# Token and embedding normalisations moved to other engines, and GpSimd's order of work changed, in a fused attention and soft mixture-of-experts kernel

### Which function is being tuned?

```python
# x (16, 112, 256), ctx (16, 375, 256); 8 heads of 64; 16 experts of 64 slots, hidden width 512
def block(x, ctx):
    xn = (x - mean(x)) / sqrt(var(x) + 1e-5)                # token norm, over the last axis
    q, k, v = split(xn @ Wq), split(ctx @ Wk), split(ctx @ Wv)
    x = x + merge(softmax(q @ k.T / 8) @ v) @ Wo + bo
    h = layernorm(layernorm(x), norm_g, norm_b)
    se = layernorm(slot_embeds, slot_g, slot_b) * scale     # embedding norm, 1024 x 256
    logits = einsum("bnd,esd->bnes", h, se)
    dispatch, combine = softmax(logits, tokens), softmax(logits, all slots)
    slots = einsum("bnd,bnes->besd", h, dispatch)
    gate = gelu(slots @ Wg + bg)
    out = (gate * (slots @ Wu + bu)) @ Wd + bd              # one set of weights for each expert
    return x + einsum("bns,bso->bno", combine, out)
```

### Which lines change?

The token norm moves from VectorE to ScalarE, as x * rstd + (-mean * rstd), for which GpSimd makes the second factor. The token statistics become VectorE's first work, and GpSimd's power for them its first. The embedding norm moves from VectorE to GpSimd in one piece, with the embedding variance ahead of the second context's split on VectorE. In GpSimd's list the subtraction of expert 0's gate weights goes ahead of the first routing power, and that of its down weights ahead of the second; the subtraction of expert 1's gate weights stays behind the second split of the routing input.

```diff
+        def norm_x():                                   # ScalarE
+            act.wait_ge(s_x_in, 16)
+            act.wait_ge(s_x_mm, B)
+            for b in range(B):
+                act.activation(xn[:, b, :], x_in[:, b, :], ACT.Identity, scale=rstd[0:N, b:b + 1],
+                               bias=minus_mean[0:N, b:b + 1]).then_inc(s_xn, 1)
...
         weight_hi(WK, slice(PIECE // 2, PIECE))
+        norm_x()
         weight_hi(WQ)
...
-        def norm_x():                                   # VectorE
-            dve.wait_ge(s_x_rs, 1)
-            for b in range(B):
-                dve.tensor_scalar(xn[:, b, :], x_in[:, b, :], meanvar[0:N, b, 0:1], rstd[0:N, b:b + 1],
-                                  ALU.subtract, ALU.mult).then_inc(s_xn, 1)
...
-        def norm_embeddings(tiles):
-            dve.wait_ge(s_se_pow, 1)
-            for t in tiles:
-                dve.tensor_scalar(se_in[:, t, :], se_in[:, t, :], se_mv[:, t, 0:1], se_rstd[:, t:t + 1],
-                                  ALU.subtract, ALU.mult).then_inc(s_se_n, 1)
...
+        statistics_x()
         context_lo(0)
         weight_lo(WK, slice(PIECE // 2, PIECE))
-        statistics_x()
-        norm_x()
...
         embedding_statistics(range(5, 8))
+        embedding_variance()
         context_lo(1)
         values_lo(0, 0)
-        embedding_variance()
         values_lo(0, 1)
...
-        norm_embeddings(range(0, 2))
...
-        norm_embeddings(range(2, 4))
...
-        norm_embeddings(range(4, 8))
         values_lo(1, 0)
         embeddings_full(0)
...
         def one_over_std_x():                           # GpSimd
             pool.wait_ge(s_x_ve, 1)
             pool.tensor_tensor(rstd[0:N, :], veps[0:N, :], minus_half[0:N, 0:B], ALU.pow).then_inc(s_x_rs, 1)
+            pool.wait_ge(s_x_rs, 1)
+            for b in range(B):
+                pool.tensor_scalar(minus_mean[0:N, b:b + 1], meanvar[0:N, b, 0:1], rstd[0:N, b:b + 1], -1.0,
+                                   ALU.mult, ALU.mult).then_inc(s_x_mm, 1)
...
         def one_over_std_embeddings():
             pool.wait_ge(s_se_step, 2 * ST + 1)
             pool.tensor_tensor(se_rstd[:], se_veps[:], minus_half[:], ALU.pow).then_inc(s_se_pow, 1)
+            pool.wait_ge(s_se_pow, 1)
+            for t in range(ST):
+                pool.tensor_scalar(se_in[:, t, :], se_in[:, t, :], se_mv[:, t, 0:1], se_rstd[:, t:t + 1],
+                                   ALU.subtract, ALU.mult).then_inc(s_se_n, 1)
...
         pool.wait_ge(s_const, 1)
+        one_over_std_x()
         weight_lo(WK, slice(0, PIECE // 2))
-        one_over_std_x()
         weight_lo(WQ)
         weight_lo(WV)
         split_biases()
+        scale_gain()
         one_over_std_embeddings()
-        scale_gain()
...
         normalise_probs(1, 2)
+        expert_lo(0, GATE)
         one_over_std(0)
-        expert_lo(0, GATE)
         split_x2(0)
         expert_lo(0, UP)
+        expert_lo(0, DOWN)
         one_over_std(1)
-        expert_lo(0, DOWN)
         split_x2(1)
         expert_lo(1, GATE)
```

More of the change, by code:

```diff
@@ L173, in build @@
     veps, rstd = sb("veps", [P, 2]), sb("rstd", [P, 2])
+    minus_mean = sb("minus_mean_over_std", [P, 2])
     neg_rowmax, comb_sum, comb_inv = sb("neg_rowmax", [N, 1]), sb("comb_sum", [N, 1]), sb("comb_inv", [N, 1])
@@ L193, in build @@
     s_x_st, s_x_mv, s_x_ve, s_x_rs = sem("x_stats"), sem("x_meanvar"), sem("x_veps"), sem("x_rstd")
+    s_x_mm = sem("x_minus_mean_over_std")
     s_st, s_mv, s_ve, s_rs = sem("out_stats"), sem("out_meanvar"), sem("out_veps"), sem("out_rstd")
```

### What did one profiled run look like?

The page is one execution under the profiler, slowest core; times in us unless marked ns, Lnnn a source line. Parts: engine busy times, 40 slices in busy tenths (PEclk is TensorE's granted clock), DMA queues, the critical chain, the costliest instruction groups (busy, mean ns, idle before and its releaser), DMA issues.

```text
span 229.5 us, 3688 instructions; the slowest of 8 cores (219.6 to 229.5 us)
## 1 busy us (share of the span) xinstructions
PE 192.9 (84%) x1000; PEld 151.2 (66%) x1000; DVE 153.8 (67%) x250; ACT 135.0 (59%) x260; POOL 103.0 (45%) x76
## 2 busy tenths in 40 slices
PE   3165799968987678889988959999999999999961
PEld 2154787747877665656765736877787778777751
DVE  0058569999857847889539558885777767776332
ACT  0072246673779336487987477575777687786321
POOL 2029803465550558203755419614664545456200
PEclk9999999996799959998899995599999999999997
DMA  6967710000000800000192998998677767600001
GB/s 152 242 206 206 228 51 1 1 1 3 0 0 4 264 11 0 1 3 0 58 277 89 272 294 287 266 334 291 218 272 243 242 220 258 235 0 0 0 3 40
DMA packets 21543, 30.27 MB, mean 132 GB/s; under 512 B 1722, under 2 KB 12250, under 8 KB 21524
## 3 DMA queue, kind: packets, MB, share of 16 engines
q1 hardware_dynamic: 21252, 29.51, 41.2%
q10 hardware_dynamic: 272, 0.52, 0.8%
HBM read 29.80 MB, written 0.23 MB: 131 GB/s over the span
## 4 chain that ended last, share of the span: by engine, by line
PE 61%; DVE 12%; issue 10%; DMA 8%; ACT 7%; POOL 1%; ACTq 0%; DVEq 0%; SPq 0%; POOLq 0%
PE banks L381 17%; PE banks L383 14%; PE banks L382 14%; PE banks L635 5%; DMA shared<-in_ctx 4%; DMA weights_raw<-in_L_ffn_Wg 4%; PE banks L647 3%; PE banks L480 2%; DVE weights_lo L958 2%; DVE keys_values_lo L958 2%; PE banks L439 2%; ACT weights_hi L715 1%; PE banks L561 1%; ACT keys_values_hi L715 1%; ACT weights_raw L794 1%
## 5 line engine op out<-in xcount | busy, mean ns | idle before, releaser
L1361 POOL TENSOR_TENSOR weights_lo<-weights_raw,weights_hi 128x1024 fp32r<-128x1024 f32 x22 | 66.4, 3021 | 44.9 <-ACT weights_hi L715 44.9
L715 ACT ACTIVATE weights_hi<-weights_raw 128x1024 fp32r<-128x1024 f32 (+1 forms) x53 | 53.3, 1036 | 6.7 <-DMA weights_raw<-in_L_ffn_Wg 5.8
L958 DVE TENSOR_TENSOR keys_values_lo<-banks,keys_values_hi 64x256 fp32r<-64x256 f32 (+4 forms) x60 | 30.6, 520 | 24.0 <-ACT keys_values_hi L715 23.2
L715 ACT ACTIVATE keys_values_hi<-banks 64x256 fp32r<-64x256 f32 (+4 forms) x60 | 26.8, 459 | 31.9 <-PE banks L383 29.3
L958 DVE TENSOR_TENSOR weights_lo<-weights_raw,weights_hi 128x1024 fp32r<-128x1024 f32 (+1 forms) x27 | 37.8, 1403 | 3.1 <-ACT weights_hi L715 3.1
L381 PE MATMUL banks<-weights_hi,slots_hi 128*128 128x512 f32 x64 | 29.9, 467 | 0.0
L383 PE MATMUL banks<-weights_hi,slots_lo 128*128 128x512 f32 x64 | 26.5, 414 | 0.0
L381 PE MATMUL banks<-weights_hi,keys_values_hi 128*128 128x256 f32 (+1 forms) x76 | 22.2, 292 | 5.1 <-DVE keys_values_lo L958 4.6
L382 PE MATMUL banks<-weights_lo,slots_hi 128*128 128x512 f32 x64 | 26.3, 411 | 0.0
L715 ACT ACTIVATE weights_hi<-banks 125x448 fp32r<-125x448 f32 (+4 forms) x29 | 14.0, 495 | 18.9 <-PE banks L420 5.3
L383 PE MATMUL banks<-weights_hi,keys_values_lo 128*128 128x256 f32 (+1 forms) x76 | 21.9, 288 | 0.0
(11 more groups left out here) (156 smaller groups left out, 393.4 us busy)
## 6 DMA issues: line engine op xcount, KB each, us to landing
weights_raw<-in_L_ffn_Wg SPq DMA_DIRECT2D x16, 512.0 KB, 6.0
weights_raw<-in_L_ffn_Wu SPq DMA_DIRECT2D x16, 512.0 KB, 6.7
weights_raw<-in_L_ffn_Wd SPq DMA_DIRECT2D x16, 512.0 KB, 5.7
weights_raw<-in_L_ffn_slot_embeds SPq DMA_DIRECT2D x1, 1024.0 KB, 13.7
weights_raw<-in_L_xattn_Wk ACTq DMA_DIRECT2D x1, 512.0 KB, 9.1
weights_raw<-in_L_xattn_Wq SPq DMA_DIRECT2D x1, 512.0 KB, 10.9
weights_raw<-in_L_xattn_Wv SPq DMA_DIRECT2D x1, 512.0 KB, 12.0
weights_raw<-in_L_xattn_Wo SPq DMA_DIRECT2D x1, 512.0 KB, 6.3
```

The costliest lines, as they stand in the source:

```text
L715: return act.activation(dst, src, ACT.Copy, **kw)
L958: return dve.tensor_tensor(dst, src, raw(hi), ALU.subtract)
L1361: pool.tensor_tensor(w_lo[:, at, :], wraw[:, at, :], raw(w_hi[:, at, :]), ALU.subtract).then_inc(s_ws_lo_pool[piece], 1)
```

### How fast was the old version?

| quantity | value |
|---|---|
| median time | 230.5 us (229.1 and 231.9) |
| profiled execution's own time | 231.14 us |
| its span on the slowest core | 229.5 us |
| TensorE (PE) busy | 192.9 us, 84% |
| VectorE (DVE) busy | 153.8 us, 67% |
| ScalarE (ACT) busy | 135.0 us, 59% |
| GpSimd (POOL) busy | 103.0 us, 45% |
| granted clock, 8 cores | 0.909 to 0.940 |

### Faster or slower?

Faster: a run takes 3.6% less time than it did.

The change makes the kernel faster: 222.7 us, the median of 12 runs, against 230.83 us for the kernel before (10 runs). The ratio is 0.9635, with a 95% interval of 0.9584 to 0.9686. The forecast was 221.3 us, with a range of 217.5 to 226.0 us. The profiled execution took 223.09 us. Every kernel here runs in one of two states, and a ratio compares only runs in the faster one, with runs of the kernel before taken beside them, while a median is over all runs, so that a ratio is not the quotient of two medians.

A forecast was written before the change was run, and what follows sets the result against it. The prediction took TensorE to wait for VectorE, and VectorE to be held by GpSimd. Gains of 3.9 + 2.5 + 3.4 = 9.8 us, less 0.6, gave 230.5 - 9.2 = 221.3 us, range 217.5 to 226.0 us.

The forecast's parts named there:

- The front: Token norm before TensorE's token transposes: on ScalarE it no longer waits for GpSimd's two weight subtractions; minus 3.9 us.
- The embeddings: Last four embedding tiles in attention: GpSimd takes all eight in an estimated 3.5 us while idle; minus 2.5 us.
- The embedding variance and small waits: Variance now ahead of the second context's split on VectorE, and small new waits: plus 0.6 us.
- The routing: Two routing-input operations on VectorE no longer run beside expert subtractions: about 1.6 and 1.8 us, minus 3.4 us in all.
- The feared way to no gain: Attention absorbs the front's gain and the second power comes 2.4 us late: about 227.5 us; chance of within 2%, 0.11.
- The collision of the dispatch normalisation with expert 1's gate subtraction: Later in the routing, VectorE's dispatch normalisation beside GpSimd's subtraction: probably stays; no size given.
- the gains reach the end: Expert stage, weight loads included, starts from the routing's end, so the gains of 9.8 us should reach the end.

### Why was the prediction right in its sum and wrong in one of its steps?

**The main cause.** The change is faster because short operations of VectorE no longer wait for long subtractions of GpSimd at three places where TensorE waits for VectorE: the token norm at the front and the two routing inputs. The front is the largest. With the token norm left on VectorE, and only GpSimd's subtractions held back until it was done, its two instructions took 0.74 us instead of 5.72 us and the kernel 226.62 us (ratio 0.9821), with a projection stage 5.9 us shorter; with the token part of the change alone it was 6.4 us shorter, and the kernel took 225.5 us (0.9772). GpSimd's new order in the routing stage alone shortened that stage by 4.0 us, and its two routing inputs from 2.42 and 2.33 us to 0.48 us each (its ratio, 0.9872 with an interval of 0.9679 to 1.0066, would not show this by itself). The whole change is 5.8 us shorter in the projections, 4.3 us shorter in the routing and 1.9 us longer in the attention.

The Trainium skill describes such a wait in SBUF — State Buffer, section "Who interferes with whom": a VectorE instruction in a two-port mode and a GpSimd instruction contend for a port pair, and the one that issues first has it for the whole instruction. The 5.72 us beside GpSimd and 0.74 us without agree; that the norm's instructions run in such a mode is shown by no run here. In length the traces differ from "whole instruction": one VectorE instruction of the changed kernel took 5.68 us and outlasted six of GpSimd's, and the measurement decides.

**The front, predicted at minus 3.9 us: right in mechanism, too small.** The prediction had the token norm wait no longer for GpSimd's two weight subtractions, and counted TensorE's idle time before the token transposes, 3.91 us on the slowest core. That idle time did go. But it differs by core, from 3.91 to 5.70 us, with a mean of 4.7 us: the slowest core has the smallest. In the means over the eight cores of the profiled executions the step from the first key projection to those transposes fell from 8.0 to 3.3 us, which is this 4.7 us. The prediction also left out the clock: in the changed kernel TensorE gets its faster clock back earlier. Core 0, the stretches 20 to 25 and 25 to 30 us, before (columns: stretch, length, busy time of TensorE, its weight loads, VectorE, ScalarE and GpSimd, granted clock, DMA share, GB/s):

```profile
20.00:25.00 5.00, 1.49 (x7) 1.52 (x8) 3.82 (x3) 0.41 (x1) 4.67 (x4) 0.50 0.85 173
25.00:30.00 5.00, 5.00 (x33) 4.97 (x32) 2.10 (x5) 2.37 (x7) 2.02 (x1) 0.80 0.79 283
```

and after:

```profile
20.00:25.00 5.00, 5.00 (x41) 4.87 (x40) 3.26 (x9) 2.52 (x6) 4.68 (x4) 1.00 0.73 175
25.00:30.00 5.00, 4.87 (x24) 3.33 (x23) 4.89 (x19) 2.41 (x5) 2.27 (x4) 1.00 0.77 276
```

The granted clock was 0.50 (1.2 GHz) in the first stretch before, and 1.00 (2.4 GHz) in the same stretch after. On this core it had fallen in both kernels at about 17 us, after TensorE had been idle for 2.1 us up to the first key projection: the matmuls of 376 columns then started every 0.31 us instead of every 0.17 us. In the changed kernel TensorE worked on without a hole, and they were back at 0.17 us from 20.0 us on. In the kernel before it stood idle from 18.5 to 23.5 us, and they were back only from 27.1 us on. (On the slowest core of the kernel before the records show a granted clock of 1.00 from 15 to 30 us, although its matmuls start every 0.31 us as well; that is why core 0 is shown.) The last two key projections with the transposes of the tokens took 4.2 us before and 3.1 us after, on the mean. Together: 4.7 + 1.1 = 5.8 us, of which the prediction had 3.9.

One of its readings was loose. The norm's pair of instructions did not end with the two subtractions, at 23.07 us, but at 24.26 us. The first ended at 23.22 us, and the second took 1.12 us beside GpSimd's next instruction, a rounding. Durations in ns of the two (least, median, most), and the rounding:

```profile
L973 DVE TENSOR_SCALAR shared<-shared,meanvar,rstd x2: 1119/2901/4683, 18.5 to 23.1; 112x256 f32<-112x256 f32 x2
...
23.02 1.09 POOL L1372 CAST weights_hi<-weights_raw 32x1024 fp32r<-32x1024 f32 x1
```

**The embeddings, predicted at minus 2.5 us: wrong in sign. This is the step that failed.** The prediction said that GpSimd could take all eight tiles in an estimated 3.5 us, in idle time ahead of the first probabilities. In the changed kernel 3.5 us would have fitted: GpSimd began at 32.45 us, and VectorE's first inverse for the probabilities was there at 36.97 us. But the eight tiles took 9.65 us, 1.22 us each. The prediction gave no working for its 3.5 us, 0.44 us for a tile; it lies near the rate of GpSimd's scalings of the probabilities, which multiply (0.594 us for 375 elements, by which 256 would take an estimated 0.41 us). On GpSimd the pass with a subtraction is the slow one: in two separate passes the subtracting one took 1.146 us and the multiplying one 0.480 us. So GpSimd began on the probabilities only at 42.08 us, late, and its scalings, Wo's subtraction and the first embedding split stood in one unbroken row up to 49.05 us. VectorE's scaling of the last two heads fell into that row: its wait at the embeddings (4.48 us) was gone, and one of 6.00 us had come in its place. TensorE then stood idle for 4.05 us, where the longest hole of this stage had been 2.5 us before; both figures are the same on all eight cores within 0.05 us. Its idle time in the stage grew from 5.3 to 6.5 us in the mean.

Half clock behind the hole is nothing new, but there is more of it: in the mean over the cores it was granted for 5.5 us of this stage before and for 8.1 us after. On the slowest core of the changed kernel it lasted from 47.9 to 61.5 us, into the attended values, whose matmuls started every 0.21 us there, and every 0.11 us before the change. So it was on two of the eight cores, and these took 39.5 us for the stage; on the other six the clock was back in time, and they took 37.9 us. The stretch 50 to 60 us on the slowest core, before (columns as above), TensorE's hole and two matmuls of the attended values (start, us):

```profile
50.00:60.00 10.00, 7.71 (x38) 6.82 (x38) 8.95 (x16) 4.27 (x8) 4.01 (x4) 0.66 0.01 2
...
52.13 0.63 PE L403 MATMUL banks<-ident,weights_raw 128*128 128x128 f32 x4 [2.51 <-DVE shared L1014]
...
61.84 0.27 PE L381 MATMUL banks<-weights_hi,keys_values_hi 125*128 125x224 f32 x1
61.95 0.27 PE L382 MATMUL banks<-weights_lo,keys_values_hi 125*128 125x224 f32 x1
```

and the stretch and two such matmuls after:

```profile
50.00:60.00 10.00, 9.50 (x43) 8.64 (x43) 8.07 (x14) 5.59 (x13) 6.02 (x7) 0.50 0.01 2
...
58.27 0.41 PE L384 MATMUL banks<-weights_lo,keys_values_hi 125*128 125x224 f32 x1
58.49 0.41 PE L385 MATMUL banks<-weights_hi,keys_values_lo 125*128 125x224 f32 x1
```

With the embedding part put back, everything else as changed, the attention stage was 1.5 us shorter (1.0 us against the six cores without the longer half clock), with no overlap between the cores of the two, and the kernel took 220.14 us. By its run times alone (0.9559, 0.9314 to 0.9804) that kernel isn't parted from the changed one (0.9635). That most of the harm lies in the row, and not in the late start, is shown by one added wait: with GpSimd held at Wo until VectorE was through, GpSimd's norm took 9.66 us, as long as in the changed kernel, the pair took 2.46 us, the attention stage was 1.2 us shorter, and the kernel had the ratio 0.9510 (0.9449 to 0.9570). Not all went: TensorE then waited 2.23 us a little later.

**The embedding variance and small waits, predicted at plus 0.6 us: open.** The prediction charged this for the variance ahead of the second context's split. The projection stage was 31.8 us in the changed kernel and 31.2 us with the embedding part put back. The difference has the size, but the cores of one execution have a standard deviation of 1.2 to 1.3 us there.

**The routing, predicted at minus 3.4 us (1.6 and 1.8): right, a little low.** The prediction had the two short operations that make the routing input no longer meet a subtraction of expert weights. Measured were 4.3 us in the change and 4.0 us with the new order alone. From the first residual to the second the step fell from 9.7 to 7.7 us, which answers to the 1.6 us, and from the second residual to the first inverse of the combine sums from 22.3 to 20.5 us, which answers to the 1.8 us. Another 0.6 us, between the two inverses of the combine sums, was in no term, and its cause stays open. The feared way to no gain, that the second power would come late behind two subtractions, did not come about: VectorE waited 0.73 us for it before and after. The collision of the dispatch normalisation with expert 1's gate subtraction was expected to stay; on the slowest core it did not (0.62 us after, 1.52 us before), in the run with the new order alone it did (1.38 us).

**That the gains reach the end: right.** The expert stage was 112.2 us before and 111.4 us after, within its spread, so what the earlier stages gave was kept.

**The sum.** Forecast were minus 9.2 us; the medians moved by 230.83 - 222.7 = 8.1 us. Errors cancelled: the front gave 1.9 us more than stated, the routing 0.9 us more, and the embeddings missed by 4.0 us (minus 2.5 forecast, plus 1.5 measured in the attention stage against the kernel with that part put back). That the total came so near is in part luck.

### What carries over to other kernels?

Where VectorE's operation takes several times what the same form takes elsewhere in the trace, look at what GpSimd has beside it: the cure may be one wait or another order on GpSimd, and here that gave nearly all that moving the work to ScalarE gave (5.9 of 6.4 us). Before work is moved to GpSimd, cost it by a row of the same operations there and not only of the same size. Then ask which of VectorE's short operations will now meet GpSimd's busy stretch, since freeing VectorE at one place can bring it into the same wait at the next.

### What did the runs show that was not expected?

- VectorE's wait does not end with the GpSimd instruction that it met. In the changed kernel it outlasted the rest of the probabilities, a subtraction of 2.35 us and one of 1.26 us, all without a gap, and ended 0.54 us after the last (49.59 against 49.05 us). Nearly all of the 6.00 us is the first of the two instructions, of 5.68 us; the second took 0.40 us. With a gap put in behind the probabilities the pair ended after 2.46 us. But a gap is not always needed: in the kernel before, the first instruction of the token norm ended 0.15 us after GpSimd's two subtractions (23.22 against 23.07 us), although GpSimd's rounding had followed them without a gap. What lets VectorE in is open. Durations in ns of VectorE's four scalings of this kind in the changed kernel (least, median, most):

```profile
L1053 DVE TENSOR_SCALAR weights_raw<-weights_raw,inv_sum x4: 402/413/5677, 43.6 to 67.8; 112x375 f32<-112x375 f32 x4
```

A part of the chain of work that ended last, in order of time, shows the row as what held the path (start, us, what):

```profile
43.79 1.73 POOL weights_raw L1398 x3
45.52 2.31 POOL weights_lo L1364
47.83 1.23 POOL slots_lo L1392
...
49.22 0.29 issue
49.51 0.68 DVE combine_lo L968
```

- On GpSimd a tile of 128x256 took 0.480 us to multiply by one scalar and by 1.0, 1.146 us to subtract one and multiply by 1.0, and 1.218 us to subtract one and multiply by another.
- The eight cores of one execution differ by more than some of the parts: the expert stage has a standard deviation of up to 2.7 us over the cores of one execution, the attention stage one of 0.5 us or less in all kernels but the changed one. A part worth 1.5 us in the attention stage, not resolved by four runs of the slowest core, is plain in that stage core by core.
